# Two layers of a feed-forward block moved from the last third of a fused kernel to its first third

**Profile.** The page is one execution under the profiler, slowest core; times in us unless marked ns, Lnnn a source line. Parts: engine busy times, 40 slices in busy tenths (PEclk is TensorE's granted clock), DMA queues, the critical chain, the costliest instruction groups (busy, mean ns, idle before and its releaser), DMA issues.

```text
span 324.2 us, 14361 instructions; the slowest of 8 cores (314.0 to 324.2 us)
## 1 busy us (share of the span) xinstructions
PE 291.3 (90%) x6184; PEld 236.0 (73%) x6184; DVE 236.8 (73%) x535; ACT 136.0 (42%) x279; POOL 150.5 (46%) x279
## 2 busy tenths in 40 slices
PE   0898899778997999999996994999999999999995
PEld 0663575456886888888985984889766987799884
DVE  4379997996579979897995694679783774554554
ACT  4397891686249364436535243264534010010100
POOL 9346042066827585937650778483667004500000
PEclk9999999985599999999999798799999999999999
DMA  6920026043022411460439014402343322030001
GB/s 133 293 90 1 1 77 157 10 81 98 3 53 34 115 37 35 90 190 5 74 46 283 13 34 67 131 4 54 61 136 99 70 34 85 20 66 4 4 2 34
DMA packets 46270, 22.92 MB, mean 71 GB/s; under 512 B 36224, under 2 KB 43264, under 8 KB 46208
## 3 DMA queue, kind: packets, MB, share of 16 engines
q1 hardware_dynamic: 46208, 22.01, 27.6%
HBM read 13.94 MB, written 8.06 MB: 68 GB/s over the span
## 4 chain that ended last, share of the span: by engine, by line
PE 50%; DMA 15%; POOL 10%; DVE 9%; SPq 7%; issue 5%; ACT 3%; ACTq 0%; DVEq 0%; POOLq 0%
PE bank L594 6%; DMA lane_n<-n_dram 6%; POOL lane_x L287 5%; PE bank L491 5%; POOL lane_t L284 5%; SPq L337 4%; DMA n_dram<-AR 4%; PE bank L612 4%; DMA x_dram<-lane_x 3%; PE bank L624 3%; PE bank L710 2%; PE bank L636 2%; PE bank L675 2%; PE bank L648 2%; PE bank L774 2%
## 5 line engine op out<-in xcount | busy, mean ns | idle before, releaser
L284 POOL TENSOR_TENSOR lane_t<-lane_n,lane_x 128x15 f32<-128x15 f32 (+7 forms) x105 | 32.8, 312 | 52.0 <-DMA lane_n<-n_dram 44.2
L594 PE MATMUL bank<-kq,Kt 64*64 64x64 f32 (+1 forms) x1024 | 45.9, 237 | 3.2 <-DVE AS L1270 1.9
L594 PEld LDWEIGHTS bank<-kq,Kt 64*64 64x64 f32 x1024 | 40.2, 138 | 8.2 <-issue 8.0
L287 POOL TENSOR_TENSOR lane_x<-lane_x,lane_t 128x15 f32<-128x15 f32 (+7 forms) x105 | 35.9, 342 | 8.2
L1846 ACT ACTIVATE kend<-Kt,ek 128x64 f32<-128x64 f32 x96 | 23.7, 338 | 4.1 <-DVE Kt L1236 4.1
L1782 ACT ACTIVATE ea<-bank,cols 128x256 f32<-128x256 f32 x32 | 13.4, 469 | 28.7 <-PE bank L547 17.4
L259 POOL TENSOR_TENSOR dk<-cum 128x512 f32<-128x512 f32 x7 | 8.9, 1265 | 35.6 <-DVE cum L1209 35.4
L1651 POOL TENSOR_TENSOR KQF<-efull,kn 128x768 f32<-128x768 f32 x8 | 16.8, 2104 | 13.6 <-ACT efull L1820 12.9
L1864 ACT ACTIVATE oS<-bank 128x512 f32<-128x512 f32 x8 | 4.8, 597 | 41.2 <-PE bank L762 41.2
L1270 DVE COPY_PREDICATED AS<-cst,bank 128x384 f32<-128x384 int32 x32 | 18.5, 580 | 4.3 <-PE bank L594 3.9
L710 PE MATMUL bank<-yS,AS 64*64 64x64 f32 x256 | 17.1, 226 | 3.2 <-issue 2.2
(11 more groups left out here) (159 smaller groups left out, 797.8 us busy)
## 6 DMA issues: line engine op xcount, KB each, us to landing
k_dram<-kend SPq DMA_DIRECT2D x8, 384.0 KB, 3.1
kend_in<-k_dram SPq DMA_DIRECT2D x32, 96.0 KB, 3.1
wt<-in_win SPq DMA_DIRECT2D x4, 640.0 KB, 6.5
XF<-x_dram SPq DMA_DIRECT2D x32, 64.0 KB, 2.4
lane_n<-n_dram SPq DMA_DIRECT2D x16, 124.0 KB, 3.3
x_dram<-lane_x SPq DMA_DIRECT2D x16, 124.0 KB, 2.6
hw<-in_h1T SPq DMA_DIRECT2D x1, 1024.0 KB, 9.7
n_dram<-AS SPq DMA_DIRECT2D x32, 32.0 KB, 2.0
```

The source lines that it names most:

```text
L284: eng.tensor_tensor(tv, lane_n[n % 2][:, m * SUB + m + 1:m * SUB + BASE].unsqueeze(2).to_broadcast([L, rows, m + 1]), xv[:, m, 0:m + 1].un ...
L287: eng.tensor_tensor(xv[:, m + 1:, 0:m + 1], xv[:, m + 1:, 0:m + 1], tv, ALU.subtract).then_inc(s["lane_step"], 1)
L594: ins = pe.matmul(v3(dst[hd[h], o:o + kinds * C], kinds)[:, :, i * SUB:(i + 1) * SUB], Kt[n % 2][hd[h], m * 96 + i * SUB:m * 96 + i * SUB ...
```

**Timings so far.**

| what | before |
|---|---|
| timed, median of 3 | 323.44 us (323.42 to 324.27) |
| the profiled execution | 326.12 us |
| span of its slowest core (core 2) | 324.2 us |
| spans of the eight cores | 314.0 to 324.2 us |
| TensorE busy | 291.3 us, 90% |
| VectorE busy | 236.8 us, 73% |
| GpSimd busy | 150.5 us, 46% |
| ScalarE busy | 136.0 us, 42% |
| mean granted TensorE clock, core 2 | 0.957 |

**Reference program.**

```
xn = layernorm(x)
out = x + attn(xn) + ffn(xn)

attn(xn):                      # 16 heads of 64, then Wo and its own residual
  kn = k / |k|;  r = clip(v - S'kn)
  S = a*S;   S = S + b * kn (v - kn S)';   o  = S'q
  R = aR*R;  R = R + g * kn (r - kn R)';   o += R'q

ffn(xn):
  h = silu(xn w1' * s1) * (xn w2' * s2)        # first layer,  128 -> 512, twice
  h = gelu(h h1' * sh1)                        # second layer, 512 -> 512
  h = gelu(h h2' * sh2)                        # third layer,  512 -> 512
  return h w3' * s3                            # last layer,   512 -> 128
```

**Change tried.** The third layer's four outputs go into SB, RB, OB and SB again in place of PA0 and PA1, and the last layer into OB in place of PA0. Both are called in the ramp, behind the products of group 1. The scans of group 0 wait until these banks have been read. The weights of both layers are loaded in the ramp rather than in the steady part. `add_ffn` adds the result before the first `add_out` and not before the last. The four Gelus of the third layer follow those of the second in one stretch between two loads of ScalarE's function tables; the table load in the tail goes. The lists of all engines are put in a new order in ramp, steady part and tail.

```diff
+        GB = (SB, RB, OB, SB)
...
 def store(n):
     need(sp, "acc_add", n + 1)
-    sp.wait_ge(s["ffn_added"], 1)
...
 def body(k):            # SyncE
+    if k == 1:
+        load_weights(3)
     lanes_out(k + 1)
     blocks_out(k + 2, 0)
-    blocks_out(k + 2, 1)
-    if k == 2:
-        load_ffn_rest()
     if k == 4:
         load_wo(4)
+    blocks_out(k + 2, 1)
+    lanes_in(k + 2)
     keys_out(k + 2)
-    lanes_in(k + 2)
-    if k == 1:
-        load_weights(3)
...
             load_weights(2)
+            load_ffn_rest()
             keys_out(0)
             blocks_out(0, 0)
+            keys_in(0)
             blocks_out(0, 1)
             lanes_in(0)
-            keys_in(0)
...
 def third_layer(o, half):
-                        need(pe, "kn", NQ)
-                    if o == 1:
-                        need(pe, "vt_sb", NQ)
-                    need(pe, "g2_sb", o - 1)
+                    if o == 3:
+                        pe.wait_ge(s["g2_sb"], 1)
                 for k in (2 * half, 2 * half + 1):
-                    ins = pe.matmul((PA0, PA1)[o % 2][:, :], hw2[...], hB[...], start=(k == 0), stop=(k == HT - 1))
+                    ins = pe.matmul(GB[o][:, :], hw2[...], hB[...], start=(k == 0), stop=(k == HT - 1))
...
 def last_layer(half):
-                        ins = pe.matmul(PA0[:, n * P:(n + 1) * P], hA[...], w3[...], ...)
+                        ins = pe.matmul(OB[:, n * P:(n + 1) * P], hA[...], w3[...], ...)
...
 # TensorE, ramp
+            second_layer(1, 3)
+            norms(2)
             products(1, 1)
-            project_r(2)
             products(1, 2)
             products(1, 3)
-            norms(2)
+            third_layer(0, 0)
+            third_layer(0, 1)
+            third_layer(1, 0)
+            third_layer(1, 1)
+            third_layer(2, 0)
+            third_layer(2, 1)
+            third_layer(3, 0)
+            third_layer(3, 1)
             products(1, 4)
+            products(1, 5)
+            level0_nx(0, 0)
+            level0_nx(0, 1)
             project_v(2)
-            products(1, 5)
-            second_layer(1, 3)
-            level0_nx(0, 0)
-            project_q(3)
-            level0_nx(0, 1)
             project_k(3)
+            last_layer(0)
             level0_zd(0, 0)
             level0_zd(0, 1)
+            project_q(3)
+            last_layer(1)
+            level1_nx(0, 0)
             project_a(3)
-            level1_nx(0, 0)
             level1_nx(0, 1)
             project_r(3)
...
 # ScalarE, ramp
+            load_functions(GELU_SET)
+            gelu(0, 0)
+            gelu(0, 1)
+            gelu(0, 2)
+            gelu(0, 3)
             gate_inverse(2)
+            gelu(1, 0)
+            to_end(1)
+            gelu(1, 1)
+            gelu(1, 2)
+            gelu(1, 3)
+            load_functions(LN_EXP_SET)
...
```

More of the change, by code:

```diff
@@ L785, in body @@
                 if k > 1:
-                    s_o(k - 2, 3)
+                    r_s(k - 2, 2)
+                norms(k + 2)
+                if k > 1:
+                    s_p(k - 2, 3)
+                    r_w(k - 2, 3)
                 products(k + 1, 0)
@@ L789, in body @@
                 if k > 1:
-                    r_w(k - 2, 3)
+                    s_o(k - 2, 3)
+                s_s(k - 1, 0)
                 products(k + 1, 1)
                 if k > 1:
+                    r_o(k - 2, 2)
                     r_y(k - 2, 3)
-                s_s(k - 1, 0)
+                s_p(k - 1, 0)
+                products(k + 1, 2)
                 if k > 1:
[L796 to L799, removed]
+                    r_o(k - 2, 3)
+                products(k + 1, 3)
                 r_y(k - 1, 0)
                 s_w(k - 1, 1)
-                products(k + 1, 3)
-                if k > 1:
-                    r_o(k - 2, 3)
+                s_o(k - 1, 0)
+                products(k + 1, 4)
                 s_y(k - 1, 1)
-                products(k + 1, 4)
-                s_o(k - 1, 0)
-                r_s(k - 1, 0)
+                project_v(k + 2)
                 s_s(k - 1, 1)
                 products(k + 1, 5)
+                s_p(k - 1, 1)
+                r_o(k - 1, 0)
+                r_s(k - 1, 0)
                 s_o(k - 1, 1)
-                r_o(k - 1, 0)
-                s_p(k - 1, 1)
+                s_w(k - 1, 2)
+                r_w(k - 1, 1)
                 if k > 1:
                     project_out(k - 2)
-                r_w(k - 1, 1)
-                s_w(k - 1, 2)
-                project_v(k + 2)
                 s_y(k - 1, 2)
+                project_q(k + 3)
+                s_s(k - 1, 2)
+                r_y(k - 1, 1)
                 level0_nx(k, 0)
-                r_y(k - 1, 1)
-                s_s(k - 1, 2)
-                project_q(k + 3)
+                level0_nx(k, 1)
+                project_k(k + 3)
+                r_s(k - 1, 1)
                 s_p(k - 1, 2)
[L825 to L832, removed]
                 level0_zd(k, 0)
                 level0_zd(k, 1)
-                project_k(k + 3)
-                r_y(k - 1, 2)
+                project_a(k + 3)
+                s_o(k - 1, 2)
+                s_w(k - 1, 3)
+                r_w(k - 1, 2)
                 project_r(k + 3)
@@ L839, in body @@
                 level1_nx(k, 1)
+                r_o(k - 1, 1)
+                s_y(k - 1, 3)
+                r_y(k - 1, 2)
             turn(0, xc, PR0)
@@ L899, in _ @@
                 body(k)
-            s_o(3, 3)
-            s_p(3, 3)
+            level1_zd(4, 0)
             r_s(3, 2)
-            level1_zd(4, 0)
             level1_zd(4, 1)
             norms(7)
+            s_p(3, 3)
             r_w(3, 3)
+            products(6, 0)
             s_y(4, 0)
-            products(6, 0)
             products(6, 1)
+            s_o(3, 3)
             s_s(4, 0)
+            r_y(3, 3)
             r_o(3, 2)
-            r_y(3, 3)
+            products(6, 2)
             s_p(4, 0)
-            products(6, 2)
+            r_o(3, 3)
             products(6, 3)
             s_w(4, 1)
-            r_o(3, 3)
             r_y(4, 0)
+            project_out(3)
+            s_y(4, 1)
             products(6, 4)
+            s_s(4, 1)
+            products(6, 5)
+            s_p(4, 1)
+            s_o(4, 0)
             r_s(4, 0)
[L921 to L929, removed]
             s_w(4, 2)
             r_w(4, 1)
-            project_v(7)
+            s_o(4, 1)
             s_y(4, 2)
             r_y(4, 1)
+            s_s(4, 2)
+            r_o(4, 0)
             level0_nx(5, 0)
             level0_nx(5, 1)
-            s_s(4, 2)
-            third_layer(0, 1)
+            level0_zd(5, 0)
             r_s(4, 1)
+            level0_zd(5, 1)
+            s_p(4, 2)
             r_o(4, 1)
[L941 to L950, removed]
+            products(7, 0)
             level1_nx(5, 0)
@@ L953, in _ @@
             s_o(4, 2)
[L954 to L957, removed]
+            r_w(4, 2)
+            s_w(4, 3)
+            products(7, 1)
             level1_zd(5, 0)
             level1_zd(5, 1)
-            products(7, 1)
-            r_o(4, 2)
+            r_y(4, 2)
+            s_y(4, 3)
+            s_p(4, 3)
+            r_s(4, 2)
+            products(7, 2)
+            s_o(4, 3)
             r_w(4, 3)
             s_y(5, 0)
-            products(7, 2)
+            r_o(4, 2)
+            r_y(4, 3)
             s_s(5, 0)
-            r_y(4, 3)
             products(7, 3)
@@ L969, in _ @@
             r_o(4, 3)
+            s_w(5, 1)
+            r_y(5, 0)
             products(7, 4)
[L971 to L972 removed]
             project_out(4)
@@ L982, in _ @@
             s_p(5, 1)
-            third_layer(2, 1)
+            level0_zd(6, 0)
+            s_w(5, 2)
+            level0_zd(6, 1)
             s_o(5, 1)
-            s_w(5, 2)
-            level0_zd(6, 0)
             s_y(5, 2)
-            level0_zd(6, 1)
+            s_s(5, 2)
             r_y(5, 1)
-            third_layer(3, 0)
-            s_s(5, 2)
             level1_nx(6, 0)
-            level1_nx(6, 1)
             s_p(5, 2)
             r_s(5, 1)
+            level1_nx(6, 1)
+            r_o(5, 0)
@@ L996, in _ @@
+            s_o(5, 2)
+            s_w(5, 3)
+            r_w(5, 2)
+            s_y(5, 3)
+            s_p(5, 3)
+            r_y(5, 2)
             level1_zd(6, 0)
-            s_w(5, 3)
             level1_zd(6, 1)
[L999 to L1003, removed]
+            r_o(5, 1)
+            r_s(5, 2)
             s_o(5, 3)
             s_y(6, 0)
-            r_y(5, 2)
-            r_o(5, 1)
+            project_v(7)
             s_s(6, 0)
-            r_s(5, 2)
+            r_w(5, 3)
@@ L1010, in _ @@
+            s_p(6, 0)
+            r_y(5, 3)
             r_o(5, 2)
-            s_p(6, 0)
-            third_layer(3, 1)
             s_w(6, 1)
-            r_w(5, 3)
+            r_y(6, 0)
+            r_o(5, 3)
             s_y(6, 1)
-            r_y(5, 3)
+            r_s(6, 0)
             s_s(6, 1)
```

(189 more changed lines are left out.)

225 lines of the change are left out of this document (94 added, 131 removed).

**Outcome.** Slower: a run takes 3.2% more time than it did.

The changed kernel takes 334.69 us (median of four; 333.29 to 344.66), the kernel before 323.86 us beside it. The ratio is 1.0323, with a 95% interval of 1.028 to 1.037: slower by 3.2%, some 10.4 us. The profiled execution took 335.26 us; its slowest core is core 2 again, with a span of 333.5 us against 324.2.

The account below looks back on a forecast made before the run. The prediction took TensorE to set the end almost everywhere behind the ramp. From 323.4 us, less 16 (tail), plus 11 (ramp), less 2 (transfer), it got 316.4 and predicted 316.5 us, range 309 to 325 us.

Parts of the forecast that it names:

- TensorE sets the end almost everywhere behind the ramp: Behind the ramp: TensorE bounds the kernel, read from 19.84 of 20 us busy between 260 and 280 us.
- 16 us of gain in the tail: Tail: 20 us of work leaves full TensorE; 16 us counted, as scan chains have less to hide behind.
- The ramp grows by 11 us: Ramp: 20 us of work added, less 3 us held by idle time and 6 us of clock, net 11 us.
- The long products win back 6 us of clock: Ramp: sixteen long 512-column products on end keep TensorE busy, winning back about 6 us of 8.5 us clock loss.
- 2 us from the transfer around 166 us: Around 166 us: the third layer's weight load leaves, next to a 4.1 us TensorE wait for inverses; 2 us gained.
- The strongest way to the other side: Slower case: ramp clock stays low or moves, chains start 17 us later, tail returns 13 us; 326.4 us; slower 0.18.

**Why the prediction was wrong.**

The forecast was 316.5 us, by 16 us won in the tail and 2 from a transfer, against 11 us lost in the ramp. The change made the kernel 3.2% slower, 334.69 us.

**The main cause.** Behind the ramp this kernel is a train of eight round trips: blocks of the products go through DRAM to single lanes, GpSimd inverts them (VectorE for the first group), and they go back through DRAM. One takes some 30 us, and each starts only when the one before has gone out. The change makes the first two late. The transfer that feeds the first starts at 60.25 us, not 52.44, since the new orders of TensorE, VectorE and SyncE put other work ahead of its inputs. The second is held again, in part because VectorE's new list has it wait 6.54 us for the return of the first trip before it scales the second group's blocks. By the start of the inverses' way back, a mean over the cores, the first trip is 9.0 us late and the second 16.2; some 6 us come back later, and the last trip is 9.2 us late. Such a delay reaches the end: a first trip started equally late in the kernel before, with no work moved, made that kernel slower by 2.7% (331.2 us), of the 3.2% that the change costs. The work that left the tail pays nothing back, because TensorE did not set the tail.

**"TensorE sets the end almost everywhere behind the ramp"**: this step failed. It was read from a busy share of 99% between 260 and 280 us. With the 20 us of both layers simply left out of the tail of the old kernel, the time was 325.7 us, a ratio of 1.006 to before. With some 3 us added to each of the last three round trips of the new kernel, and no work for any compute engine, it became 10.0 us slower. In the old kernel the same addition gave 10 us in the one execution that can be compared. The layers had filled time in which TensorE would have waited; it only looked full. A rival is that TensorE did set the tail and that the slower clock of an emptier engine took the gain away. The trace speaks against it: a round trip in the new kernel's tail takes 30.1 us, and the chain runs through it for 29 us on end with no TensorE. Behind the last trip there is TensorE in the chain, and there the clock was not separated. The Trainium skill, Perfetto Trace Analysis, "Identifying the Most-Contended Engine", says to optimize the engine with the highest occupancy first, and warns in the same place that the matmul's busy share is no good measure of how close TensorE is to its limit. The runs bear out the warning: the engine busy for 90% of the span lost 20 us of work and the time did not fall. What set the pace, a round trip over several engines, has no busy share of its own.

**"16 us of gain in the tail"**: it measured nothing. The freed time became idle time and slow clock, 14.29 us busy of 20 at a granted clock of 0.70 where it had been 19.84 at 1.00.

**"The ramp grows by 11 us"**: the size was near for the first group, the reason wrong. The mark at which `level0` of group 0 runs moved by 9.1 us (79.3 to 88.4), but the second round trip starts its way back 16.2 us late. Most of this is not the added work: with the two layers left out of the new kernel's ramp, the mark is at 88.8 us and TensorE waits 4.0 us there for the inverses, the second trip is still 14.0 us late, and the time falls only to 332.0 us. In the new kernel the third layer runs from 65 to 79 us, in a wait, and `level0_nx` starts 0.5 us later than without it. Where it does not fit the wait, it costs: in the old orders it ran from 74 to 90 us and the kernel took 345.3 us; behind the two last products of group 1 it ran from 76 to 91 us and the kernel took 343.0 us.

**"The long products win back 6 us of clock"**: right that the clock comes back. It was 0.71 and 0.61 from 70 to 90 us and is 1.00 there after the change; with the third layer left out it is at 0.50 to 0.60 from 70 to 100 us. No run shows time won by it; the kernel without the third layer, at the low clock, is the faster one by about 2 us. The Trainium skill, TensorE: Matmul & The Clock Gate, "What's actually happening", says that the half rate is the default state and activity releases it, with the two levels 1.2 and 2.4 GHz. The traces show both, near 0.50 and at 1.00.

**"2 us from the transfer around 166 us"**: right in kind, too small. With the weights' load gone from that place, the step from group 3 to group 4 took 29.7 us instead of 35.8, some 6 us less. The same shows with the load moved and the old orders kept (29.3 us), and not with the first trip late and the load in place (35.4 us). This is what brought the delay of 16.2 us down to 10.1.

**The strongest way to the other side** had the loss begin with the clock staying low and the chains starting 17 us later. The clock did not stay low. The first trip was 9 us late, but the second 16, near the 17 it named, for another reason. It erred in the same point as the forecast: it still counted 13 us back from the tail.

**What stays open.** An attempt to start the first trip early in the new kernel (337.2 us, 335.4 us without the two layers) only moved the wait: the transfer began at 54.5 us, but VectorE reached the inverses at 69.1. The order on VectorE that holds the second trip was read from the trace and not changed in a run. So how much of the loss a good repair of the ramp's order would take back was not measured. Which of the three lists delays the first trip most was not told apart, and the 2.6 us lost behind the last trip have no cause shown.

**What to carry to other kernels.**

Before counting freed engine time as gain, leave that work out and time the kernel: here it showed that 20 us of TensorE work in the tail were free. Where several groups pass one after another through a serial exchange, follow the start of every trip: here a first trip 7.8 us late, by the mean over the cores, left the end 7.3 us late, however full the engines looked behind it. Filler costs little if it fits a wait and starts in time for it, here about 2 us for 18 us of work; started 11 us later, the third layer held the next step by 10 us and the kernel by 8.

**What the runs showed of the hardware.**

A lull in TensorE can cost beyond itself. In the new kernel without the two layers it was busy 1.97 us of 10 from 70 to 80 us, and then got a clock of 0.50 and 0.54 over the next 20 us, although it was busy 8.20 and 9.63 us of 10 there. In such stretches a busy share near 100% does not mean full speed: from 80 to 90 us of the kernel before it was 10.00 of 10 at 0.61.

A small copy of 32 KB costs SyncE about 0.5 us of its list (17 in 8.54 us). The Trainium skill, DMA: Bandwidth & Descriptors, "Anatomy of one DMA", puts a fixed cost near 2 us on each transfer that GpSimd issues, mostly the wait for its completion. The transfers here are issued by SyncE: the small copies took 1.7 us from issue to landing, and the four hops of a round trip of 30 us took 3.1 to 4.4 us each.
